# Row maxima taken two heads at a time, second parts cast on GpSimd, query projection in another PSUM bank

## The diff under test

The row scores of two heads go into two of three banks side by side, and one reduction over both takes their maxima; single heads in between use the third bank, and the last head the first one. The 16 heads become 11 groups, 5 pairs and 6 singles, and the last maxima come a slot earlier. The second parts of keys and queries are cast on GpSimd. The query projection is written to `misc`, and no longer waits for the piece before it in `pj`, nor does the next piece wait for it.

```diff
@@ -592,7 +592,9 @@
     QS = [[sb(f"QS{k}{j}", [SHIFT_ROW + 1, NH, S], BF16) for j in range(2)] for k in range(2)]
     V = [sb(f"V{k}", [128, 2, CHUNKS, NH, VW]) for k in range(2)]
     RING = 6
-    MAXIMA = {9: (2, 0, 2), 10: (2, 2, 2), 11: (2, 4, 2), 0: (1, 6, 2), 1: (1, 8, 1), 2: (1, 9, 2), 3: (1, 11, 1), 4: (1, 12, 2), 5: (1, 14, 1), 6: (1, 15, 1)}
+    HEADS = [(0, 2), (2, 1), (3, 2), (5, 1), (6, 2), (8, 1), (9, 2), (11, 1), (12, 2), (14, 1), (15, 1)]
+    GROUPS_OF = len(HEADS)
+    MAXIMA = {9: (2, (0,)), 10: (2, (1, 2)), 11: (2, (3,)), 0: (1, (4,)), 1: (1, (5,)), 2: (1, (6,)), 3: (1, (7,)), 4: (1, (8,)), 5: (1, (9, 10))}
     PT = [sb(f"PT{k}", [128, W]) for k in range(RING)]
     nm = sb("nm", [S, NH], BF16)
     ones = sb("ones", [NH, SC], BF16)
@@ -619,7 +621,7 @@
     lt_out = [sem(f"lt_out{j}") for j in range(2)]
     stack_in = [sem(f"stack_in{j}") for j in range(2)]
     st_bank, mx_bank, pv_bank, pj, misc = m.bank[0:2], m.bank[2:5], m.bank[5], m.bank[6], m.bank[7]
-    MX = len(mx_bank)
+    mx_pair = m.psum[0:S, 2 * 512:4 * 512].rearrange("p (a n) -> p a n", a=2)[:, :, 0:SC]
     N = PAIRS
     NW = 7 * 16
 
@@ -641,11 +643,15 @@
 
 
         if slot not in MAXIMA:
-            return B, None, None, None, 0
-        ahead, first, n = MAXIMA[slot]
+            return B, None, None, ()
+        ahead, groups = MAXIMA[slot]
         if ahead == 1:
-            return b + 1, 1 - j, k if j == 0 else 1 - k, first, n
-        return b + 2, j, 1 - k, first, n
+            return b + 1, 1 - j, k if j == 0 else 1 - k, groups
+        return b + 2, j, 1 - k, groups
+
+    def bank_of(g, i):
+
+        return 2 if g % 2 and g < GROUPS_OF - 1 else i
 
     with nc.Block() as block:
         @block.sync
@@ -743,7 +749,7 @@
                     pe.matmul(pj[:, 0:SC], wk[:, i * 128:(i + 1) * 128], ctxK[:, :], start=True, stop=True).then_inc(s["k_ps"], 1)
                 elif kind == "q":
                     for e in range(KE):
-                        mm = pe.matmul(pj[:, 0:GT], wq[:, e, i * 128:(i + 1) * 128], m.x1T[:, e, bass.ds(q * GT, GT)], start=(e == 0), stop=(e == KE - 1))
+                        mm = pe.matmul(misc[:, 0:GT], wq[:, e, i * 128:(i + 1) * 128], m.x1T[:, e, bass.ds(q * GT, GT)], start=(e == 0), stop=(e == KE - 1))
                     mm.then_inc(s["q_ps"], 1)
                 else:
                     pe.wait_ge(s["ctxV_in"], (q + 1) * 16)
@@ -751,7 +757,9 @@
 
             def prior(p, j, slot):
 
-                work = pieces(p, j)
+                work = {x: y for x, y in pieces(p, j).items() if y[0] != "q"}
+                if pieces(p, j)[slot][0] == "q":
+                    return s["q_sb"], 0
                 before = [x for x in work if x < slot]
                 if before:
                     return evicted(*work[max(before)])
@@ -759,6 +767,7 @@
                     work = pieces(p - 1, 1) if not isinstance(p, int) or p > -2 else {}
                 else:
                     work = pieces(p, 0)
+                work = {x: y for x, y in work.items() if y[0] != "q"}
                 return evicted(*work[max(work)]) if work else (s["k_sb"], 0)
 
             def weigh(b, k, j, slot):
@@ -780,18 +789,20 @@
                     b = p * 2 + j
                     work = pieces(p, j)
                     for slot in range(SLOTS):
-                        a, jj, kk, first, nh = maxima(b, j, slot, k)
+                        a, jj, kk, groups = maxima(b, j, slot, k)
 
                         def row_scores(i):
 
-                            if i < nh and there(a, B):
-                                h = first + i
-                                if h == 0:
+                            if i < len(groups) and there(a, B):
+                                g = groups[i]
+                                if g == 0:
                                     pe.wait_ge(stack_in[jj], (p + 2) * LOADS * 16)
-                                after(pe, s["max_done"], a * NH + h + 1 - MX)
-                                if h == 0:
                                     after(pe, s["mT_sb"], a)
-                                pe.matmul(mx_bank[h % MX][0:S, 0:SC], QS[kk][jj][0:SHIFT_ROW, h, :], KS[kk][jj][0:SHIFT_ROW, h, :], start=True, stop=True).then_inc(s["max_ps"], 1)
+                                after(pe, s["max_done"], a * GROUPS_OF + g - 1)
+                                first, n = HEADS[g]
+                                for h in range(first, first + n):
+                                    mm = pe.matmul(mx_bank[bank_of(g, h - first)][0:S, 0:SC], QS[kk][jj][0:SHIFT_ROW, h, :], KS[kk][jj][0:SHIFT_ROW, h, :], start=True, stop=True)
+                                mm.then_inc(s["max_ps"], 1)
 
                         if there(b, B):
 
@@ -815,11 +826,15 @@
                                 weigh(b, k, j, slot - 1 - CHUNKS + c)
                         if there(b + 1, B) and slot == 7:
 
-                            pe.wait_ge(s["max_done"], (b + 1) * NH + NH)
+                            pe.wait_ge(s["max_done"], (b + 2) * GROUPS_OF)
                             pe.transpose(mx_bank[0][0:NH, 0:S // 2].bitcast(BF16), nm[:, :], idb[0:S, 0:S]).then_inc(s["mT_ps"], 1)
                         row_scores(1)
                         if slot in work:
-                            project(*work[slot], prior(p, j, slot))
+                            kind, q, i = work[slot]
+                            if kind == "q":
+                                after(pe, s["x2T_sb"], b - 1)
+                                after(pe, s["q_sb"], q * 2 + i)
+                            project(kind, q, i, prior(p, j, slot))
                         if there(b - 2, B) and slot == 0:
 
                             pe.wait_ge(s["x2_done"], b - 1)
@@ -830,6 +845,8 @@
                             if slot == 7:
 
                                 pe.wait_ge(s["aN_done"], b)
+                                if there(p + 2 + j, N):
+                                    pe.wait_ge(s["q_sb"], (p + 2 + j) * 2 + 2 - j)
                                 after(pe, s["x2T_sb"], b - 1)
                                 for u in range(UNITS):
                                     mm = pe.matmul(misc[0:S, 0:E], aN[:, u * S:(u + 1) * S], wo[:, u, :], start=(u == 0), stop=(u == UNITS - 1))
@@ -866,22 +883,16 @@
                             dve.wait_ge(s["rz_done"], b)
                             after(dve, s["wo_ps"], b - 1)
                             dve.tensor_tensor(aN[:, :], aT[:, :], rz[:, :], ALU.mult).then_inc(s["aN_done"], 1)
-                        a, _, _, first, nh = maxima(b, j, slot, k)
+                        a, _, _, groups = maxima(b, j, slot, k)
                         if there(a, B):
 
-                            for h in range(first, first + nh):
-                                dve.wait_ge(s["max_ps"], a * NH + h + 1)
-                                if h == 0:
+                            for g in groups:
+                                first, n = HEADS[g]
+                                dve.wait_ge(s["max_ps"], a * GROUPS_OF + g + 1)
+                                if g == 0:
                                     after(dve, s["mT_ps"], a)
-                                dve.tensor_reduce(nm[:, h:h + 1], mx_bank[h % MX][0:S, 0:SC], AX.X, ALU.max, negate=True).then_inc(s["max_done"], 1)
-                        if slot in (4, 6) and there(b + 4, B):
-
-                            t = (4, 6).index(slot)
-                            dve.wait_ge(s["k_rest"], (b + 4) * KE + t + 1)
-                            dve.tensor_copy(kp[:, 1, t, :], kr[:, t, :]).then_inc(s["k2"], 1)
-                        if j == 0 and slot == 8 and there(p + 2, N):
-                            dve.wait_ge(s["q_rest"], p + 3)
-                            dve.tensor_copy(qp[:, :, 1], qr[:, :, :, :]).then_inc(s["q2"], 1)
+                                src = mx_pair if n == 2 else mx_bank[bank_of(g, 0)][0:S, 0:SC]
+                                dve.tensor_reduce(nm[:, first:first + n], src, AX.X, ALU.max, negate=True).then_inc(s["max_done"], 1)
                         if there(b - 1, B):
                             if slot == 8:
 
@@ -954,7 +965,7 @@
                                 act.activation(kf[:, i, :], pj[:, 0:SC], ACT.Identity, bias=bk[:, i:i + 1]).then_inc(s["k_sb"], 1)
                             elif kind == "q":
                                 after(act, s["q_rest"], q)
-                                act.activation(qf[:, :, i, :], pj[:, 0:GT].rearrange("p (b s) -> p b s", b=2), ACT.Identity, bias=bqs[:, i:i + 1], scale=DK ** -0.5).then_inc(s["q_sb"], 1)
+                                act.activation(qf[:, :, i, :], misc[:, 0:GT].rearrange("p (b s) -> p b s", b=2), ACT.Identity, bias=bqs[:, i:i + 1], scale=DK ** -0.5).then_inc(s["q_sb"], 1)
                             else:
                                 after(act, s["pv_ps"], (q - 3) * SLOTS)
```

(9 more changed lines are left out.)

## The computation

```python
def _L0_xattn_ref(q, k, v, Wq, bq, Wk, bk, Wv, bv, Wo, bo):
    ...
    qh = (q @ Wq + bq).reshape(B, LQ, HEADS, D_K).transpose(0, 2, 1, 3)
    kh = (k @ Wk + bk).reshape(B, LKV, HEADS, D_K).transpose(0, 2, 1, 3)
    vh = (v @ Wv + bv).reshape(B, LKV, HEADS, D_K).transpose(0, 2, 1, 3)
    scale = 1.0 / np.sqrt(D_K)
    scores = jnp.einsum('bhqd,bhkd->bhqk', qh, kh) * scale
    attn = jax.nn.softmax(scores, axis=-1)
    out = jnp.einsum('bhqk,bhkd->bhqd', attn, vh)
    concat = out.transpose(0, 2, 1, 3).reshape(B, LQ, D_MODEL)
    return concat @ Wo + bo
```

## Baseline

| what | value |
| --- | --- |
| time, median of 3 runs | 1166.01 us (1163.58 to 1167.11) |
| the profiled execution: time, span | 1164.41 us, 1162.5 us |
| PE, DVE, ACT, POOL busy over the span | 82%, 74%, 50%, 47% |
| granted TensorE clock, 420 to 870 us | 1.00 |
| mean busy share of the DMA engines, 500 to 600 us | 0.72 |

### Profiler output for the unedited kernel

The page is one execution under the profiler, slowest core; times in us unless marked ns, Lnnn a source line. Parts: engine busy times, 40 slices in busy tenths (PEclk is TensorE's granted clock), DMA queues, the critical chain, the costliest instruction groups (busy, mean ns, idle before and its releaser), DMA issues. The chain is left out here.

```text
span 1162.5 us, 28063 instructions
## 1 busy us (share of the span) xinstructions
PE 957.1 (82%) x9176; PEld 759.3 (65%) x9176; DVE 857.2 (74%) x1699; ACT 577.1 (50%) x1172; POOL 546.3 (47%) x599
## 2 busy tenths in 40 slices
PE   3677788787724899999999999999994798999996
PEld 2577777777612466666666666666662587887886
DVE  3689999999643677777777877777763867777775
ACT  1455565565211376666666766667673123322222
POOL 4667766766354444444444444444201533333333
PEclk9799999999855799999999999999996799999999
DMA  4100110100015877677777676777601100000001
GB/s 123 32 25 17 32 32 16 32 24 8 16 43 146 218 173 169 159 177 179 168 171 182 163 176 161 162 179 172 160 5 51 44 5 21 21 20 19 18 19 32
DMA packets 88740, 103.69 MB, mean 89 GB/s; under 512 B 33586, under 2 KB 81780, under 8 KB 85492
## 3 DMA queue, kind: packets, MB, share of 16 engines
q1 hardware_dynamic: 88676, 102.87, 35.7%
HBM read 74.81 MB, written 27.87 MB: 88 GB/s over the span
## 5 line engine op out<-in xcount | busy, mean ns | idle before, releaser
L876 DVE TENSOR_REDUCE nm<-bank 112x1 bf16<-112x375 f32 x512 | 260.8, 545 | 50.8 <-PE bank L794 43.8
L920 ACT ACTIVATE PT<-bank 128x448 f32<-128x448 f32 x384 | 207.3, 543 | 154.6 <-PE bank L806 153.6
L794 PE MATMUL bank<-KS,QS 126*112 126x375 bf16 x512 | 156.1, 339 | 8.4 <-ACT mT L945 4.8
L806 PEld LDWEIGHTS bank<-QS,KS 127*128 127x128 bf16 x1536 | 109.8, 98 | 58.1 <-ACT PT L920 12.5
L806 PE MATMUL bank<-QS,KS 127*128 127x112 bf16 x1536 | 139.2, 213 | 8.4 <-DMA QS<-mT 4.9
L1296 POOL TENSOR_TENSOR hT<-h,hT 128x448 fp32r<-128x448 f32 x64 | 81.7, 1308 | 128.8 <-DVE hT L123 128.8
L1002 POOL TENSOR_TENSOR xres<-x,b_rows 112x256 f32 (+1 forms) x32 | 23.2, 725 | 203.7 <-DVE x L901 203.7
L1261 ACT ACTIVATE h<-bank,b 128x448 f32<-128x448 f32 x64 | 40.6, 635 | 124.2 <-PE bank L1136 120.1
L130 PE MATMUL bank<-w,hT 128*112 128x256 f32 x768 | 99.4, 285 | 1.1 <-POOL hT L1296 1.0
L130 PEld LDWEIGHTS bank<-w,hT 128*112 128x112 f32 x768 | 94.7, 178 | 8.4 <-issue 6.0
L773 PE MATMUL bank<-PT,V 128*17 128x112 f32 x3072 | 98.5, 261 | 0.2 <-ACT aT L925 0.2
(11 more groups left out here) (161 smaller groups left out, 2041.6 us busy)
## 6 DMA issues: line engine op xcount, KB each, us to landing
k_parts<-kp SPq DMA_DIRECT2D x32, 562.5 KB, 5.0
KS<-k_parts SPq DMA_DIRECT2D x32, 562.5 KB, 5.2
KS<-k_parts SPq DMA_DIRECT2D x32, 375.0 KB, 5.9
ctxK<-in_ctxT SPq DMA_DIRECT2D x32, 187.5 KB, 2.6
KS<-k_parts SPq DMA_DIRECT2D x32, 187.5 KB, 6.0
ctxV<-in_ctxT SPq DMA_DIRECT2D x32, 187.5 KB, 4.4
q_parts<-qp SPq DMA_DIRECT2D x16, 336.0 KB, 5.3
QS<-q_parts SPq DMA_DIRECT2D x32, 168.0 KB, 5.6
```

The costliest lines, as they stand in the source:

```text
L794: pe.matmul(mx_bank[h % MX][0:S, 0:SC], QS[kk][jj][0:SHIFT_ROW, h, :], KS[kk][jj][0:SHIFT_ROW, h, :], start=True, stop=True).then_inc(s["m ...
L806: mm = pe.matmul(st_bank[slot % 2][:, i * S:(i + 1) * S], KS[k][j][:, u * 4 + i, CHUNK[c]:CHUNK[c] + 128], QS[k][j][:, u * 4 + i, :], star ...
L876: dve.tensor_reduce(nm[:, h:h + 1], mx_bank[h % MX][0:S, 0:SC], AX.X, ALU.max, negate=True).then_inc(s["max_done"], 1)
L920: act.activation(PT[(j * SLOTS + slot) % RING][:, :], st_bank[slot % 2][:, 0:W], ACT.Exp).then_inc(s["pt_done"], 1)
```

## Timing with the edit

The edit saved 0.74% of the run time.

| kernel | median | ratio to the kernel before, 95% interval |
| --- | --- | --- |
| before | 1166.47 us (1163.58 to 1168.76, 6 runs) | |
| changed | 1157.63 us (1155.42 to 1161.29, 6 runs) | 0.9926 [0.9904, 0.9948] |

The profiled execution of the changed kernel took 1155.42 us, with a span of 1153.5 us, 9.0 us less than the span before. Nearly all of it comes from the attention phase. The queue writes the transposed maxima of each batch into QS by one DMA, 32 in all; from the first to the last of them 474.84 us pass before (391.29 to 866.13) and 466.01 us after (391.61 to 857.62). A batch, measured between two such DMAs in the full pipeline, takes 15.52 us before and 15.21 us after. The phase starts no later to speak of: the first of these DMAs moved by 0.32 us.

What follows compares the result with a forecast made beforehand. The prediction took TensorE to set the pace in the attention phase, busy 94.57 of 100 us. From 1166 us it took 14 for the bank and 3 for the pairs, added 3 for the casts: 1152 us, range 1143 to 1163 us.

Steps and rivals of the forecast that it cites:

- The bank: Attention phase, before the v piece: moving the queries to the other bank removes TensorE's 0.53 us stand, 27 batches, 14 us.
- The pairs: Row-score maxima on TensorE's path: a 0.18 us wait saved less a new one of about 0.1, 3 us gained at most.
- VectorE's relief: Attention phase: pairs at some 0.95 us and casts gone relieve VectorE by over 1 us a batch, counting only where TensorE waits.
- The casts at the start: GpSimd at the phase's start: two more 0.50 us casts cost about 1 us in each of three or four batches, 3 us lost.
- The strongest way to the other side: Only two places for pairs: five pairs each hold TensorE up 0.2 us, 30 batches lose 30 us, time about 1182 us.

## Afterwards

### Why the prediction was right in sum and wrong in its terms

The change saved 8.8 us (1166.47 to 1157.63 us); the prediction was 14 us, at 1152 us with a range of 1143 to 1163 us. The main cause of the gain is one thing: the query projection left the PSUM bank that it shared with the projections of keys and values, and TensorE no longer stands in front of the piece of the value projection that follows it. With that alone the kernel took 1148.09 us, 18 us less than before, 0.67 us a batch. The pairs gave about half of it back: with them alone undone, the changed kernel took 1147.25 us.

- **The bank: right in mechanism, undersized.** The prediction took the idle time that the trace shows before the value piece, 0.53 us in 27 batches, 14 us. Measured with the bank alone: ratio 0.9843, about 18 us, and 15.52 to 14.85 us a batch. The stretch around the piece shrank by 0.80 us (1.59 to 0.79): beside the idle time, 0.27 us went as the weights of the piece are now loaded under the matmul before it. The step that failed is to take "0.53 us" of idle time for the price of the wait.
- **The pairs: the failed step.** The prediction said that on TensorE's path the pairs were worth a wait of 0.18 us less a new one of about 0.1 us, "3 us gained at most" (by these two numbers 27 x 0.08 = 2 us). They lose: the kernel before with pairs alone took 1172.11 us, ratio 1.0057 [1.0038, 1.0075], and in both settings a batch grows by 0.35 to 0.36 us, 6.5 to 10 us in all by the medians. The prediction looked for waits for the maxima only, and not at what the new order of heads does to the chain behind it. That chain starts at a set of transposed scores near the end of each batch (slot 11): they release an Exp on ScalarE, behind it ScalarE reads a value piece out of its bank, and only then may TensorE write the next key piece there, 1.44 us after the scores. What comes before these scores is not absorbed. Of the 0.36 us a batch, 0.32 arise there, and split thus: a third head stands before the scores (0.17 us with one head alone moved there), the wait for the transposed maxima is no longer the last in its place (0.11 us: the scores come 2.39 us after the DMA that writes the transposed maxima with the waits in another order, against 2.50), and 0.04 us remain, about the wait for the first pair's reduction (0.23 us instead of 0.18; this last part was not tested by itself).
- **VectorE's relief: right that it counts only where TensorE waits.** A pair took 938 ns, against an estimate of 0.95 us, and VectorE does 10 us less in 100. It idles instead.
- **The casts at the start: wrong.** The prediction charged 3 us, as about 1 us in each of three or four batches (its own terms, two casts of 0.50 us less 0.29, make 0.7). GpSimd's second batch ended 0.7 us later, but the transfer that it waited for next landed no later, and the first DMA that writes maxima moved by 0.32 us. With the bank changed it came at 391.22 us without the casts and at 390.15 with them. In the full pipeline the casts do nothing either: 14.85 us a batch with and without them.
- **The strongest way to the other side**, that the pairs have too few places in PSUM and hold TensorE up, is real but not in this kernel: with three pairs put into a ring of three banks it cost 0.70 us a batch, and ate all the gain of the bank (1166.90 us). The changed kernel's own order keeps such waits at about 0.2 us each.

So the sum came into its range by luck, as its errors have both signs: some 4 us too little for the bank and 3 too much for the casts, against 9 to 13 us on the pairs.

### What to carry to other kernels

Where one engine's fixed order sets the pace, look in the trace for stretches between it and a second engine that keep their length when the work between them moves (here 1.44 us from scores over an Exp and ScalarE's read of a bank to the next projection): work put before such a stretch costs its full time, work put into it may be free. Joining two reductions saves a start on the reducing engine, but the pair begins with its second part and frees both banks at its end, so it gained nothing here, where that engine is not the bound; no run shows a case where it is. And where an instruction has several waits ahead of it, try the one that is met last at the last place.

### What the runs showed of the hardware that was not expected

- The order of two waits before a matmul matters: 0.23 us from the releasing copy to the matmul with a long-met wait behind the late one, 0.14 us with the late one last; together with the same at the output projection and two waits left out, 0.18 us a batch and 5.5 us in the kernel (1157.63 to 1152.11 us). Why each costs that much was not measured apart.
- GpSimd's differences `kr` (L983 before, L994 after, 128x375) took 1.09 us in the mean in the full pipeline before and 0.90 after. Before, 28 of 56 took 0.90 us, as all do after, and the other 28 took 1.25 to 1.54 us. Each of the slow ones, and none of the others, lies beside VectorE's cast of `kp`, as here in the kernel before:

```profile
603.27 1.26 POOL L983 TENSOR_TENSOR kr<-kf,kp 128x375 f32<-128x375 f32 x1
...
603.42 0.35 DVE L881 CAST kp<-kr 128x375 bf16<-128x375 f32 x1
```

The 1.26 us are the 0.90 of an undisturbed difference and the 0.35 of the cast. The Trainium skill (SBUF — State Buffer, "SBUF: two separate sides") has GpSimd and some VectorE instructions share a pair of ports, which the one that starts first holds for its whole instruction while the other waits. The lengths agree with a whole instruction. The order does not: the difference had started 0.15 us before the cast, and yet it is the longer one. Spans on GpSimd are rough in the profile, so this stays open. As GpSimd is off the path, it cost nothing here: with the bank changed a batch took 14.85 us with the slow differences and without them.
